# Last attention layer: one of eight transposes of the exponentials by VectorE and through DRAM

## What was changed

In the first step of each pair (head 0, first row tile) TensorE makes no transposes. VectorE transposes the 128x1024 exponentials in 32x32 blocks into the tile e_t. SyncE writes e_t to DRAM (one transfer of 0.5 MB) and, two steps later, reads it back in four transfers that put each block in its place in et_blocks, which holds head 0. The steps in which ScalarE copies both banks are now steps 2 and 5 of eight; they were 1 and 5. `attend` waits for the four transfers too. The core of the diff:

```diff
...
     PREP = {10: (X, 0), 11: (X, 1), 12: (K, 0), 13: (K, 1), 20: (Q, 0), 21: (Q, 1), 22: (V, 0), 23: (V, 1)}
     ORDER = list(PREP.values())
     NP = len(ORDER)
-    BOTH = range(1, STEPS, 4)
-    ATTEND = {0: [0, 1], 2: [2, 3], 4: [4, 5], 6: [6, 7]}
+    TURNS = 7
+    BOTH = (2, 5)
+    ATTEND = {0: range(0, 2), 2: range(2, 4), 4: range(4, 6), 6: range(6, 8)}
     LOADS, FIRST_LOADS = 16 * 4, 16 * 4 * NH
     with ExitStack() as ctx:
         m = Mem(nc, ctx, "l3")
...
         e_s = m.sb("e_s", [P, 4, N])
         rmin = m.sb("rmin", [P, STEPS])
         rsum, rinv = m.sb("rsum", [P, PAIRS, 2, NH]), m.sb("rinv", [P, 2, 2, NH])
-        et = [m.sb(f"et{k}", [P, NH, NT, PW]) for k in range(2)]
+        et = [m.sb(f"et{k}", [P, NH - 1, NT, PW]) for k in range(2)]
+        et_blocks = [m.sb(f"et_blocks{k}", [P, 2, 4, NT, HD]) for k in range(2)]
+        e_t = m.sb("e_t", [P, N])
         oT = m.sb("oT", [P, 2, PW])
         y = m.sb("y", [P, 2, 2, C])
         norm = RowNorm(m, 2)
...
         s = {n: m.sem(n) for n in (
             "passed", "x_cur", "x_ps", "x_left", "hi_done", "first0", "first1", "first2", "first3", "k_out", "q_out", "k_in", "q_in0", "q_in1",
             "s_ps", "l_done", "e_done", "et_ps0", "et_ps1", "et_done0", "et_done1", "v_ps", "oT_done", "o_ps",
-            "rinv_done", "turned_left", "y_done", "out_done0", "out_done1")}
-
-        CREDIT = {"l_done": 2, "et_ps1": 4, "et_done0": 1, "et_done1": 1, "v_ps": 2, "x_cur": 1, "oT_done": 1, "o_ps": 2, "x_left": 1,
+            "e_t_done", "e_t_out", "et_in", "rinv_done", "turned_left", "y_done", "out_done0", "out_done1")}
+
+        CREDIT = {"l_done": 2, "et_done0": 1, "et_done1": 1, "v_ps": 2, "x_cur": 1, "oT_done": 1, "o_ps": 2, "x_left": 1,
                   "out_done0": 16, "out_done1": 16}
         block = ctx.enter_context(nc.Block())
 
...
         def free(eng, name, use):
 
             eng.wait_ge(s[name], use + 1)
+
+        def by_tensor(st):
+
+            return TURNS * (st // 8) + max(0, st % 8 - 1)
+
+        def turned_tiles(ib, h, i2, k):
+
+            if h == 0:
+                return et_blocks[ib % 2][:, i2, :, 4 * k:4 * k + 4, :].rearrange("p a j c -> p j a c")
+            return et[ib % 2][:, h - 1, 4 * k:4 * k + 4, i2 * P:(i2 + 1) * P].rearrange("p j (a c) -> p j a c", c=HD)
+
+        GT = by_tensor(STEPS)
 
         def load_k(eng, par, g, h, src, sem):
             eng.dma_start(as_f32(k4[par][g * HD:(g + 1) * HD, h, :]), as_f32(src[h * HD:(h + 1) * HD, :])).then_inc(sem, 16)
...
                     sp.dma_start(as_f32(q4[g * HD:(g + 1) * HD, :, part]), keep.q_stage[g // 2, :, part].rearrange("(h r) n -> r h n", r=HD))\
                         .then_inc(s[f"q_in{half}"], 16)
 
+            def move_turned(b, par, st):
+
+                ib = st // 8
+                use = b * PAIRS + ib
+                sp.wait_ge(s["e_t_done"], use + 1)
+                sp.sem_inc(s["passed"], 1)
+                sp.dma_start(keep.e_turned[ib % 2], e_t[:]).then_inc(s["e_t_out"], 16)
+
+            def place_turned(b, par, st):
+                ib = st // 8
+                use = b * PAIRS + ib
+                free(sp, "v_ps", use)
+                sp.sem_inc(s["passed"], 1)
+                sp.wait_ge(s["e_t_out"], 16 * (use + 1))
+                sp.sem_inc(s["passed"], 1)
+                for q in range(4):
+                    blocks = keep.e_turned[ib % 2, :, q * NT * HD:(q + 1) * NT * HD]
+                    sp.dma_start(et_blocks[ib % 2][q * HD:(q + 1) * HD, 0].rearrange("p a j c -> p a (j c)"),
+                                 blocks.rearrange("(a r) n -> r a n", r=HD)).then_inc(s["et_in"], 16)
+
             def store(b, v):
                 norm.wait_done(sp, b * PAIRS + v)
                 sp.sem_inc(s["passed"], 1)
...
                     .then_inc(s[f"out_done{v % 2}"], 16)
 
             def step(at, st):
+                if st % 8 == 0 and (now := at(st)):
+                    move_turned(*now)
+                if (behind := at(st - 2)) and behind[2] % 8 == 0:
+                    place_turned(*behind)
                 if (behind := at(st - 15)) and behind[2] % 8 == 7:
                     store(behind[0], behind[2] // 8)
                 if st == 14 and (later := at(st + STEPS)):
...
             def turn(b, par, st):
                 pe.wait_ge(s["e_done"], b * STEPS + st + 1)
                 for k in range(2):
-                    free(pe, f"et_done{k}", b * STEPS + st)
+                    free(pe, f"et_done{k}", b * GT + by_tensor(st))
                     for j in range(4):
                         last = nc.tensor.transpose(pE[k][:, j * P:(j + 1) * P], e_s[:, st % 4, (4 * k + j) * P:(4 * k + j + 1) * P],
                                                    keep.ident[:])
...
             def attend(b, par, ib, tiles):
 
                 if 0 in tiles:
-                    done(pe, "et_done0", b * STEPS + 8 * ib + 8)
-                    done(pe, "et_done1", b * STEPS + 8 * ib + 8)
+                    done(pe, "et_done0", b * GT + by_tensor(8 * ib + 8))
+                    done(pe, "et_done1", b * GT + by_tensor(8 * ib + 8))
+                    pe.wait_ge(s["et_in"], 16 * 4 * (b * PAIRS + ib + 1))
                     if ib == 0:
                         done(pe, "x_left", b * NP + ORDER.index((V, 1)) + 1)
                     free(pe, "oT_done", b * PAIRS + ib)
                 for j in tiles:
                     for h in range(NH):
-                        last = nc.tensor.matmul(pV[h * HD:(h + 1) * HD, :], v_n[par][:, j, h * HD:(h + 1) * HD],
-                                                et[ib % 2][:, h, j, :], start=j == 0, stop=j == NT - 1)
+                        e_j = et[ib % 2][:, h - 1, j, :] if h else et_blocks[ib % 2][:, :, :, j, :].rearrange("p i a c -> p (i a) c")
+                        last = nc.tensor.matmul(pV[h * HD:(h + 1) * HD, :], v_n[par][:, j, h * HD:(h + 1) * HD], e_j,
+                                                start=j == 0, stop=j == NT - 1)
                 if NT - 1 in tiles:
                     last.then_inc(s["v_ps"], 1)
 
...
                 last.then_inc(s["o_ps"], 1)
 
             def step(at, st):
-                if now := at(st):
+                if st % 8 and (now := at(st)):
                     turn(*now)
                 if st in PREP and (later := at(st + STEPS)):
                     prepare(later[0], later[1], *PREP[st])
...
 
             def evacuate(b, par, st):
                 ib, h, i2 = st // 8, st % 8 // 2, st % 2
-                if st % 8 == 0:
+                if st % 8 == 1:
                     free(act, "v_ps", b * PAIRS + ib)
-                done(act, "et_ps0", b * STEPS + st + 1)
-                nc.scalar.copy(et[ib % 2][:, h, 0:4, i2 * P:(i2 + 1) * P], pE[0][:].rearrange("p (j i) -> p j i", i=P))\
+                done(act, "et_ps0", b * GT + by_tensor(st) + 1)
+                nc.scalar.copy(turned_tiles(ib, h, i2, 0), pE[0][:].rearrange("p (j a c) -> p j a c", a=4, c=HD))\
                     .then_inc(s["et_done0"], 1)
-                if st in BOTH:
-                    done(act, "et_ps1", b * STEPS + st + 1)
-                    nc.scalar.copy(et[ib % 2][:, h, 4:8, i2 * P:(i2 + 1) * P], pE[1][:].rearrange("p (j i) -> p j i", i=P))\
+                if st % 8 in BOTH:
+                    done(act, "et_ps1", b * GT + by_tensor(st) + 1)
+                    nc.scalar.copy(turned_tiles(ib, h, i2, 1), pE[1][:].rearrange("p (j a c) -> p j a c", a=4, c=HD))\
                         .then_inc(s["et_done1"], 1)
 
             def copy_sum(b, par, ib):
...
             def step(at, st):
                 if ahead := at(st + 1):
                     exponential(*ahead)
-                if now := at(st):
+                if st % 8 and (now := at(st)):
                     evacuate(*now)
                 if (behind := at(st - 8)) and behind[2] % 8 == 7:
                     copy_sum(behind[0], behind[1], behind[2] // 8)
...
             def row_min(b, par, st):
                 ib, i2 = st // 8, st % 2
                 done(dve, "s_ps", b * STEPS + st + 1)
-                free(dve, "et_ps1", b * STEPS + st)
+                if st % 8 == 4:
+                    dve.wait_ge(s["e_t_done"], b * PAIRS + ib + 1)
+                elif not isinstance(b, int) or b * STEPS + st >= 4:
+                    done(dve, "et_ps1", b * GT + by_tensor(st - 4) + 1)
                 dve.sem_inc(s["passed"], 1)
                 nc.vector.tensor_tensor_reduce(out=e_s[:, st % 4, :], in0=pS[st % 2][:].rearrange("p a b -> p (a b)"),
                                                in1=keep.neg_a[:, 2 * ib + i2, :], scale=1.0, scalar=3e38, op0=ALU.add, op1=ALU.min,
                                                accum_out=rmin[:, st:st + 1]).then_inc(s["l_done"], 1)
 
+            def turn(b, par, st):
+
+                use = b * PAIRS + st // 8
+                if not isinstance(use, int) or use > 0:
+                    dve.wait_ge(s["e_t_out"], 16 * use)
```

(17 more changed lines are left out.)

## The program it belongs to

```
q, k, v = split(h @ W)                                   # 8 graphs, 4 heads, 1024 x 32
scores = einsum('bhid,bhjd->bhij', q, k) / sqrt(32) + mask   # mask: -inf where adj == 0
attn = softmax(scores, axis=-1)
out = einsum('bhij,bhjd->bhid', attn, v)
x = layernorm(x + out)
```

## The kernel as it stood

| | |
|---|---|
| time before, median of 3 | 1537.22 us (1536.77 to 1538.16) |
| the profiled execution's own time | 1536.33 us |
| its span | 1534.5 us |
| PE busy, whole span | 1415.8 us (92%) |
| DVE busy | 1035.2 us (67%) |
| ACT busy | 911.9 us (59%) |
| mean granted TensorE clock | 0.963 |
| k loads of 512 KB on SPq, median from issue to landing | 8.1 us |
| q loads of 256 KB on SPq, the same | 5.0 us |

### Profiler output for the unedited kernel

One profiled execution on the slowest core, in us unless ns is written; L12 is line 12 of the kernel. 1 busy time (PEld: TensorE's weight loads), 2 busy tenths in 40 slices (PEclk: granted clock), 3 DMA queues, 4 the chain that ended last, 5 costly groups with the idle time before them and its releaser, 6 DMA issues. The chain is left out here.

```text
span 1534.5 us, 27803 instructions
## 1 busy us (share of the span) xinstructions
PE 1415.8 (92%) x9364; PEld 1100.4 (72%) x9364; DVE 1035.2 (67%) x2095; ACT 911.9 (59%) x1667; POOL 267.9 (17%) x406
## 2 busy tenths in 40 slices
PE   6999999979999999999589853899999999999997
PEld 4788888858888888888478432666666666666665
DVE  5988888943342242332378564789888898889897
ACT  3666666652141141232423556899998898889896
POOL 1244433310010010100180022011111111111112
PEclk9999999989999999999889975899999999999999
DMA  7000000000000000000000001352533334251510
GB/s 223 1 1 1 0 0 0 0 25 1 1 0 0 0 0 0 0 0 0 13 1 1 0 0 30 101 136 70 126 90 92 90 94 126 56 144 36 145 39 15
DMA packets 39939, 63.64 MB, mean 41 GB/s; under 512 B 4896, under 2 KB 22688, under 8 KB 39840
## 3 DMA queue, kind: packets, MB, share of 16 engines
q1 hardware_dynamic: 39456, 61.56, 15.4%
q10 hardware_dynamic: 384, 0.79, 0.2%
HBM read 39.26 MB, written 18.87 MB: 38 GB/s over the span
## 5 line engine op out<-in xcount | busy, mean ns | idle before, releaser
L1583 DVE CUSTOM_DVE_ANT_0 l_e_s<-l_pS,keep_neg_a 128x1024 f32<-128x1024 f32 x256 | 311.9, 1219 | 32.3 <-PE l_pS L1459 24.7
L1531 ACT ACTIVATE l_e_s<-l_e_s,l_rmin 128x1024 f32<-128x1024 f32 x256 | 296.3, 1157 | 15.0 <-DVE l_rmin L1583 14.5
L1442 PEld LDWEIGHTS l_pE<-keep_ident,l_e_s 128*128 128x128 f32 x2048 | 222.0, 141 | 97.3 <-issue 86.1
L1442 PE MATMUL l_pE<-keep_ident,l_e_s 128*128 128x128 f32 x2048 | 279.7, 280 | 8.5 <-issue 5.6
L679 PE MATMUL l_ps<-graph_a2t,l_n_hi 128*128 128x512 f32 x512 | 200.9, 392 | 4.4 <-DVE l_n_lo L802 4.4
L679 PE MATMUL l_ps<-graph_a2t,l_n_lo 128*128 128x512 f32 x512 | 200.3, 391 | 0.0
L1459 PE MATMUL l_pS<-l_k,l_q 128*128 128x512 f32 x512 | 192.7, 458 | 8.2 <-DMA l_q<-l_lo_s 8.2
L1539 ACT COPY l_et<-l_pE 128x512 f32<-128x512 f32 x256 | 148.9, 582 | 36.8 <-PE l_pE L1442 34.7
L1592 DVE COPY l_et<-l_pE 128x512 f32<-128x512 f32 x192 | 132.1, 688 | 16.7 <-PE l_pE L1442 15.7
L1473 PE MATMUL l_pV<-l_et,l_v_n 128*32 128x256 f32 x2048 | 136.4, 385 | 0.0
L140 POOL TENSOR_TENSOR l_ln_ve<-l_ln_mv,l_ln_consts 128x2 f32<-128x2 f32 x64 | 12.8, 200 | 673.4 <-DVE l_ln_mv L127 673.4
(11 more groups left out here) (219 smaller groups left out, 2524.9 us busy)
## 6 DMA issues: line engine op xcount, KB each, us to landing
l_k<-k_stage SPq DMA_DIRECT2D x28, 512.0 KB, 8.1
l_q<-q_stage SPq DMA_DIRECT2D x56, 256.0 KB, 5.0
keep_x_all<-in_x SPq DMA_DIRECT2D x8, 512.0 KB, 7.1
l_a_f<-in_adj SPq DMA_DIRECT2D x8, 512.0 KB, 9.4
out_x<-l_y SPq DMA_DIRECT2D x32, 128.0 KB, 1.8
k_stage<-l_hi_s SPq DMA_DIRECT2D x7, 512.0 KB, 2.6
k_stage<-l_lo_s SPq DMA_DIRECT2D x7, 512.0 KB, 3.6
q_stage<-l_hi_s SPq DMA_DIRECT2D x7, 512.0 KB, 2.6
```

The lines of the kernel that those rows point to most:

```text
L1442: last = nc.tensor.transpose(pE[k][:, j * P:(j + 1) * P], e_s[:, st % 4, (4 * k + j) * P:(4 * k + j + 1) * P], keep.ident[:])
L1531: nc.scalar.activation(e_s[:, st % 4, :], e_s[:, st % 4, :], ACT.Exp, bias=rmin[:, st:st + 1], scale=-1.0, accum_out=rsum[:, st // 8, st % ...
L1583: nc.vector.tensor_tensor_reduce(out=e_s[:, st % 4, :], in0=pS[st % 2][:].rearrange("p a b -> p (a b)"), in1=keep.neg_a[:, 2 * ib + i2, :] ...
```

## Forecast, written ahead of the run

The prediction took TensorE to bound the last layer, with VectorE nearly level. From 1537 us it took off 22 for the turns saved and added 7 for waits on the DRAM trip: 1522 us, range 1502 to 1543.

## On the chip

Run time went up by 2.5%.

The change makes the kernel slower: 1575.38 us (median of 4, 1574.97 to 1577.49) against 1536.99 beside it, a ratio of 1.0252 (95% interval 1.0234 to 1.0269), or 38.4 us. The profiled execution's span is 1573.4 us; the mean granted clock is 0.960, where it was 0.963.

What follows compares the result with a forecast made beforehand.

Steps and rivals of the forecast that it cites:

- a turn less on TensorE is time saved: Last layer: TensorE sets the pace; 32 turns of 1.09 us less save at most 35 us, 22 us counted on.
- VectorE has room for half a microsecond more: VectorE, per eight steps: a 1.2 us transpose replaces a 0.69 us eviction, 15.6 + 0.5 = 16.1 us against TensorE's 16.5.
- busy times per eight steps: Last layer, eight steps of 17.6 us: VectorE busy for some 15.6 us, ScalarE for some 15.9.
- The duration of the transpose: VectorE's new 128x1024 transpose: estimated at 1.2 us, since its other pass over that shape takes 1.22.
- The trip through DRAM: Queue with k and q loads: turned block returns just when TensorE wants it; about 1 us wait per graph, 7 in all.
- The counter-case: Round trip 4 us late in two of four row pairs per graph: 64 less 22 saved, about 1579 us; slower: chance 0.22.

## Afterwards

### Why the prediction was wrong

The main cause: VectorE and the DMA queue had too little slack for the work that came to them, and the turn taken from TensorE gave little back. With one turn in eight left out and nothing in its place, the kernel took 1533.5 us against 1538.2 of before, 4.6 less. VectorE's 32 transposes alone add 27.0 us to that; they are enough to turn the gain into a loss. The transfers alone add 29.9. Both together add 43.0, so they overlap in part, and how much of the 43.0 is put down to each depends on which is added first: 27.0 and then 16.1, or 29.9 and then 13.1.

**The step that failed is that a turn less on TensorE is time saved.** The prediction let TensorE set the pace, took at most 32 x 1.09 = 35 us and, with VectorE's longer work in, counted on 22. With the transposes in place and no transfers the kernel was 22.3 us slower than before, not 22 faster. TensorE did bind before, but by little. The chain of work that ended last, on the pages of the kernel before and of the run with the turn left out (the layer is some 37% of the span):

```profile
PE 35%; ACT 1%; DVE 1%; issue 1%; ACTq 0%; DMA 0%; POOL 0%; POOLq 0%; DVEq 0%
```

```profile
PE 25%; issue 6%; DVE 3%; ACT 3%; SPq 1%; DVEq 0%; DMA 0%; POOL 0%; ACTq 0%; POOLq 0%
```

The layer is a ring of scores, row minimum, exponential, turn and eviction, with two buffers for the scores and one for each half of the turned tile. When TensorE comes early, it waits for the others: its products stood idle for 23.1 of 500 us with the turn left out, for 7.0 before, and the waits before its weight loads now name ScalarE's evictions, the exponential and the row minimum. Which of these binds next was not tested by a run. One part stays open besides: the run with the turn left out also had ScalarE's double copies in steps 2 and 5 in place of 1 and 5, and by the estimate from the changed kernel in the old order this may hide some 10 us of saving. Even so the transposes' 27.0 would outweigh it.

TensorE's busy share, 76.6 to 79.8 of 80 us, could not show how near the next limit was. The Trainium skill, "Perfetto Trace Analysis", section "Identifying the Most-Contended Engine", calls matmul busy time a poor measure of how close TensorE is to its roofline, since pipelined instructions look smaller in the trace. The trace agrees that the share misleads here (32 turns of 1.09 us left out, 4.6 us gained); that the pipelining is the reason no run here shows.

**The step that VectorE has room for half a microsecond more failed too.** Its 68 to 72 busy us of 80 are an average. In light steps of the kernel before it worked without a gap, 1.14 us from the start of a row minimum to an eviction and 0.60 from there to the next row minimum, 1.74 in all:

```profile
1209.94 1.22 DVE L1583 CUSTOM_DVE_ANT_0 l_e_s<-l_pS,keep_neg_a 128x1024 f32<-128x1024 f32 x1
1211.08 0.08 DVE L1583 DVE_READ_ACCUMULATOR2_ANT l_rmin<- 128x1 f32 x1
1211.08 0.69 DVE L1592 COPY l_et<-l_pE 128x512 f32<-128x512 f32 x1
1211.68 1.22 DVE L1583 CUSTOM_DVE_ANT_0 l_e_s<-l_pS,keep_neg_a 128x1024 f32<-128x1024 f32 x1
```

Its idle time lay in other steps. Added to the kernel before, with all of TensorE's turns in place, the transpose made 1536.4 us into 1568.8: 32.4 / 32 = 1.01 us for each transpose of 1.24 us. Added where TensorE's turn and the eviction were already left out it cost 27.0 / 32 = 0.84. The prediction's busy times per eight steps (15.6 us for VectorE, 15.9 for ScalarE) are also 0.1 to 0.2 us above what its two stretches give (15.5 and 15.7); nothing hangs on that.

**The duration of the transpose was right**: estimated at 1.2 us, measured at 1.241. The Trainium skill, "Vector Engine (DVE) Microarchitecture Reference", section "3.8 The reshape front-end and per-opcode configuration", has the 32x32 transpose keep up one element per cycle and lane; the trace agrees so far as this pass over 1024 elements per partition costs what VectorE's other pass over them costs, 1.241 against 1.214 us.

**The trip through DRAM: mechanism right, size too small.** The prediction had the block queue behind the k loads and come just in time, 7 us in all. With VectorE's transposes in place the transfers cost 16.1 us, without them 29.9. Half of the 16.1 is one wait that the prediction had not looked for: at the start of the layer SyncE was still issuing the first q loads, the first block left late, TensorE stood idle for 7.4 us, and the first graph took 77.8 us in place of 70.0. In all later graphs together the transfers cost 7.6 us beside the transposes and 22.0 without them; that the slower VectorE hides their lateness fits this, but was not tested by itself.

When the transfers were made but TensorE did not read their result, 15.0 us of the 29.9 were left. SyncE waits in order for the round trip behind the k loads and reaches the staging of the next graph's q later, 16.4 us after its k loads against 13.6 with neither cost, and the first scores of that graph wait for it (the distance to its first row minimum grew from 2.57 to 3.79 us). The other 14.9 us are what TensorE's reading of the block costs. How much of the 15.0 is the order of the queue and how much the greater traffic (154 against 95 GB/s) was not separated.

**The counter-case came near by luck.** The prediction gave 1579 us for blocks that come 4 us late twice in a graph, 64 us of waits less a saving of 22. The time measured, 1575, is close to it, but by another way: 4.6 saved and 43.0 added, in which VectorE's transposes have a part that the counter-case left out.

ScalarE's double copies put back into their old steps left the changed kernel at 1573.0 us (1568.2 to 1581.4), not told apart from 1575.4. There what the old order saved in a graph's first 31 steps, some 1.2 us, was lost again in the wait for the next graph's q.

### What to carry to other kernels

Read a pipeline's limit step by step and not from busy shares: look for the steps in which an engine's instructions follow each other without a gap, since most of the work added there lengthens the kernel, even on an engine that is a tenth idle on average (1.01 us for each 1.24 us here). Before work is moved from one engine to another, run the kernel with the work simply left out; if that gains little, only a destination that costs still less can pay. Leave everything else as it was in such a run; the one here also had the copies in another order. Two costs that are each priced alone don't add up: 27.0 and 29.9 us came to 43.0 together. A transfer added to a queue can also delay what stands behind it in program order, above all where the issuing engine must wait for a round trip, and its first use, at the start of a stage, is worth a look of its own.

### What the runs showed of the hardware

TensorE's clock fell after the long wait at the start of the layer. The windows of the changed kernel there:

```profile
979.00:983.00 4.00, 0.70 (x3) 0.21 (x2) 1.84 (x4) 2.54 (x5) 0.00 (x0) 1.00 0.53 180
983.00:987.00 4.00, 0.00 (x0) 0.00 (x0) 2.21 (x3) 0.00 (x0) 0.00 (x0) 0.66 0.71 250
987.00:991.00 4.00, 3.92 (x25) 2.74 (x26) 0.00 (x0) 0.84 (x2) 0.00 (x0) 0.50 0.46 118
991.00:995.00 4.00, 4.00 (x39) 2.83 (x39) 3.16 (x5) 3.62 (x8) 0.00 (x0) 0.99 0.10 32
```

TensorE was idle for 7.4 us, and the granted clock went from 1.00 to 0.50 (1.2 GHz) and stayed there for about 4 us after work had begun again, so that a product of `attend` took 0.61 to 0.65 us in place of 0.38 to 0.42. The first graph took 7.8 us longer than in the run without the transfers, a little more than the wait itself. The costs of the two new pieces of work also did not add up: 27.0 and 29.9 us alone, 43.0 together.
